# Last rows of a mixture of experts added by one-hot products instead of a scatter, and the final sums of three terms split over two engines

**Profiler page.** The page is one execution under the profiler, slowest core; times in us unless marked ns, Lnnn a source line. Parts: engine busy times, 40 slices in busy tenths (PEclk is TensorE's granted clock), DMA queues, the critical chain, the costliest instruction groups (busy, mean ns, idle before and its releaser), DMA issues.

```text
span 1619.3 us, 18550 instructions
## 1 busy us (share of the span) xinstructions
PE 1454.1 (90%) x7000; PEld 1019.8 (63%) x7000; DVE 681.6 (42%) x1298; ACT 370.3 (23%) x659; POOL 374.3 (23%) x412
## 2 busy tenths in 40 slices
PE   6848999995999999999988999898899999999980
PEld 4527888884888888878866676676444444444430
DVE  3336666463543414316246777767311111111114
ACT  3322222221432222221322232232211111111110
POOL 1001111110221523325311432323312222222210
PEclk8988999996998999998999999999999999999995
DMA  6967333534421101101110430245689999999968
GB/s 214 377 227 182 82 101 85 131 98 137 130 72 58 52 0 40 39 27 33 59 32 27 175 105 20 79 150 197 251 309 394 399 392 400 398 392 398 400 237 317
DMA packets 121300, 292.17 MB, mean 180 GB/s; under 512 B 19201, under 2 KB 36609, under 8 KB 121217
## 3 DMA queue, kind: packets, MB, share of 16 engines
q1 hardware_dynamic: 96368, 240.44, 41.8%
q10 hardware_dynamic: 17680, 33.82, 5.5%
q0 software_dynamic: 7168, 16.78, 4.2%
HBM read 240.41 MB, written 50.59 MB: 180 GB/s over the span
## 4 chain that ended last, share of the span: by engine, by line
PE 53%; DVE 7%; SPq 7%; DMA 5%; issue 2%; POOL 2%; ACT 1%; POOLq 0%; DVEq 0%; ACTq 0%
PE sc L1424 7%; PE tb L102 5%; PE acc L102 5%; PE acc L104 5%; PE acc L103 5%; PE tb L104 4%; PE tb L103 4%; PE acc L1445 3%; PE acc L1402 3%; SPq L977 3%; SPq L980 2%; PE sc L102 2%; PE sc L104 2%; PE sc L103 2%; PE acc L1398 2%
## 5 line engine op out<-in xcount | busy, mean ns | idle before, releaser
L1112 POOL TENSOR_TENSOR f_h_lo<-f_h,f_h_hi 128x512 fp32r<-128x512 f32 x64 | 83.1, 1298 | 312.9 <-ACT f_h_hi L1547 312.9
L1851 DVE TENSOR_TENSOR e_h<-e_sg,sc 128x384 f32<-128x384 f32 x32 | 17.7, 555 | 240.8 <-PE sc L1424 240.8
L1760 DVE TENSOR_TENSOR f_h<-f_relu 128x512 f32<-128x512 f32 x64 | 53.5, 836 | 135.0 <-ACT f_relu L1543 129.9
L102 PE MATMUL tb<-f_xt_hi,up_hi 128*128 128x512 f32 x256 | 105.9, 414 | 3.2 <-DVE a_kbd L1791 2.2
L103 PE MATMUL tb<-f_xt_hi,up_lo 128*128 128x512 f32 x256 | 103.9, 406 | 0.0
L104 PE MATMUL tb<-f_xt_lo,up_hi 128*128 128x512 f32 x256 | 103.8, 406 | 0.0
L102 PE MATMUL acc<-dn_hi,f_h_hi 128*128 128x512 f32 x256 | 100.1, 391 | 0.2 <-POOL f_h_lo L1112 0.2
L104 PE MATMUL acc<-dn_lo,f_h_hi 128*128 128x512 f32 x256 | 99.7, 389 | 0.0
L103 PE MATMUL acc<-dn_hi,f_h_lo 128*128 128x512 f32 x256 | 99.6, 389 | 0.0
L1445 PE MATMUL acc<-e_wd,e_ht 128*64 128x512 f32 x384 | 89.5, 601 | 8.1 <-DVE e_ht L1854 8.1
L97 POOL TENSOR_TENSOR e_carriers<-ident 1x1 f32<-1x1 f32 x64 | 23.8, 372 | 311.0 <-ACT e_y L1617 307.1
(11 more groups left out here) (243 smaller groups left out, 3304.2 us busy)
## 6 DMA issues: line engine op xcount, KB each, us to landing
e_wg<-in_L_ffn_w_gate SPq DMA_DIRECT2D x64, 768.0 KB, 19.1
e_wu<-in_L_ffn_w_up SPq DMA_DIRECT2D x64, 768.0 KB, 21.3
e_wd<-in_L_ffn_w_down SPq DMA_DIRECT2D x64, 768.0 KB, 20.2
v_hi_d<-f_v2hi ACTq DMA_DIRECT2D x16, 512.0 KB, 4.6
v_lo_d<-f_v2lo ACTq DMA_DIRECT2D x16, 512.0 KB, 6.2
a_v_hi<-v_hi_d SPq DMA_DIRECT2D x16, 512.0 KB, 6.6
a_v_lo<-v_lo_d SPq DMA_DIRECT2D x16, 512.0 KB, 10.0
o_parts<-sums_d SPq DMA_DIRECT2D x16, 512.0 KB, 7.7
```

What stands on the lines that cost most here:

```text
L102: pe.matmul(out, l_hi, r_hi, start=first, stop=False)
L1112: pool.tensor_tensor(h_lo[:, c % 2, :], h_f[:, :], h_hi[:, c % 2, :].bitcast(F32), ALU.subtract)\
L1760: dve.tensor_tensor(h_f[:, :], relu[:, :], relu[:, :], ALU.mult).then_inc(h_done, 1)
```

**Old kernel.**

| what | value |
|---|---|
| time, median of 3 runs | 1614.25 us |
| the profiled execution's own time | 1621.11 us |
| its span | 1619.3 us |
| mean granted TensorE clock | 0.952 |
| DMA in 1540 to 1576 us | 246 GB/s, 69% busy |
| DMA in 1564 to 1576 us | 26 GB/s, 19% busy |
| DMA in 1576 to 1619 us | 299 GB/s, 84% busy |
| TensorE busy in 1576 to 1619 us | 0.00 us |
| VectorE busy in 1576 to 1619 us | 19.60 us, 16 instructions |
| loads of `sums_d` at the end | 16 of 512 KB |
| stores of the output | 8 of 512 KB |

**Task.**

```python
x_ec = xf[tok_ec]                                   # 64 experts x 64 slots of gathered tokens
g = jax.nn.silu(jnp.einsum('ech,ehi->eci', x_ec, w_gate))
u = jnp.einsum('ech,ehi->eci', x_ec, w_up)
y = jnp.einsum('eci,eih->ech', g * u, w_down)
contrib = (y * w_ec[..., None]).reshape(-1, h)
combined = jnp.zeros_like(xf).at[tok_ec.reshape(-1)].add(contrib)
sg = jax.nn.silu(xf @ w_sh_gate)
su = xf @ w_sh_up
combined = combined + sg * su @ w_sh_down
...
x = x + _L1_ffn_ref(_layernorm(x, axis=-1), ...)
```

**Modification.** The rows of the last two pairs (LATE = 2) are no longer scattered. ScalarE writes them scaled and rounded to `late_hi`, VectorE writes what the rounding lost to `late_lo`, and VectorE makes for each of the two pairs a 128 x 2048 table of ones and zeros (slot by token). For each block of 128 tokens (`fin`, 16 of them) TensorE multiplies the table with both parts of both pairs, four products of 128x512, into one of four PSUM banks. SyncE starts to load `sums_d` when the scatter of pair 29 (counted from 0) has landed, into sixteen buffers of their own, the last two groups after pair 30's down product. GpSimd adds `rxt` to the second half of a group, VectorE adds that to the first half (`mix`, 8 of them), and then for each block the product in PSUM (`fin`); each block is stored by itself, in sixteen stores of 256 KB.

```diff
@@ -586,7 +586,8 @@
 NSLOT = 7
-PARTS = 3
+LATE = 2
+GROUPS = NT // 2
 NRING = 5
...
@@ -740,7 +741,12 @@
             unit += 1
-        plan += [("ht", q)] + ([("xg", q + 1)] if q + 1 < QS else []) + [("ey", q)]
+        plan += [("hot", 0)] if q == QS - LATE else [("mix", 0)] if q == QS - 1 else []
+        plan += [("ht", q)] + ([("xg", q + 1)] if q + 1 < QS else [])
+        plan += [("hot", 1)] if q == QS - LATE else [("mix", 1)] if q == QS - 1 else []
+        plan.append(("ey", q))
+    for n in range(GROUPS):
+        plan += [("fin", 2 * n), ("fin", 2 * n + 1)] + ([("mix", n + 2)] if n + 2 < GROUPS else [])
     assert unit == len(units)
...
@@ -845,8 +851,13 @@
     carriers = at("e_carriers", 153.5, [1, 2 * QS])
-    parts = at("o_parts", 16, [P, PARTS, 2, 2, D])
-    total = at("o_total", 64, [P, PARTS, 2, D])
+    one_hot = at("o_onehot", 16, [P, LATE, T // NE, NE], F32R)
+    part = [[at(f"o_part{n}_{j}", kb, [P, 2, D]) for j, kb in enumerate(kbs)] for n, kbs in enumerate((
+        (82, 86), (90, 94), (98, 102), (106, 110), (114, 154), (32, 36), (126, 130), (134, 138)))]
+    late_hi = at("o_yhi", 122, [P, LATE, D], F32R)
+    late_lo = [at("o_ylo0", 150, [P, D], F32R), at("o_ylo1", 146, [P, D], F32R)]
+    sixty_four, late_tok = at("o_sixty_four", 144.25, [P, T // NE]), at("o_tok", 144.375, [P, LATE])
+    late_shift = at("o_shift", 144, [P, LATE, T // NE])
...
@@ -920,14 +931,16 @@
...
         gu_ld = semaphores(*(f"e_gu_ld{s}" for s in range(NSLOT)))
...
         gathered = semaphores(*(f"e_gathered{i}" for i in range(3)))
-        part_ld = semaphores(*(f"o_part_ld{i}" for i in range(PARTS)))
-        out_stored = semaphores(*(f"o_stored{i}" for i in range(PARTS)))
+        part_ld = semaphores(*(f"o_part_ld{n}" for n in range(GROUPS)))
+        (out_stored,) = semaphores("o_stored")
...
@@ -961,6 +974,8 @@
             return dram[first_row + n * 2 * P:first_row + (n + 1) * 2 * P, :].rearrange("(g p) d -> p g d", p=P)
+
+        late_banks = (sc[:, 0, :], sc[:, 1, :], tb[:, 0, :], tb[:, 1, :])
...
@@ -1087,22 +1102,23 @@
                         load_down(x)
-                elif kind == "e_up":
+                elif kind == "e_up" and 2 * u[1] + NSLOT < NE:
                     sp.wait_ge(u_full, u[1] + 1)
...
                             load_gate_up(x)
-                elif kind == "ey":
+                elif kind == "ey" and 2 * u[1] + NSLOT < NE:
                     sp.wait_ge(y_full, u[1] + 1)
...
                             load_down(x)
-            sp.wait_ge(scattered, QS * 16)
-            for n in range(NT // 2):
-                if n >= PARTS:
-                    sp.wait_ge(added, 2 * (n - PARTS + 1))
+            sp.wait_ge(scattered, (QS - LATE) * 16)
+            sp.wait_ge(u_full_s, len(UNITS) - ST)
+            for n in range(GROUPS):
+                if n == 6:
+                    sp.wait_ge(y_full, QS - 1)
                 for j in range(2):
-                    sp.dma_start(parts[:, n % PARTS, j, :, :], group(sums_d, n, j * ROWS)).then_inc(part_ld[n % PARTS], 16)
+                    sp.dma_start(part[n][j][:, :, :], group(sums_d, n, j * ROWS)).then_inc(part_ld[n], 16)
...
@@ -1192,6 +1208,7 @@
                     pool.wait_ge(out_done, 6)
+                    pool.wait_ge(shift_in, 2)
                     pool.wait_ge(xn_stored[0], NT // 2 * 16)
...
@@ -1199,12 +1216,18 @@
                         pool.wait_ge(a_stored[st], NB * 16)
-                elif kind == "ey":
+                elif kind == "ey" and u[1] < QS - LATE:
                     q = u[1]
...
                         gather(q + 3)
+                elif kind == "mix":
+                    n = u[1]
+                    pool.wait_ge(part_ld[n], 32)
+                    pool.wait_ge(u_act, by("gd", len(UNITS)) if n // 2 == LAST else by("gd", len(UNITS) - ST))
+                    pool.tensor_tensor(part[n][1][:, :, :], part[n][1][:, :, :],
+                                       rxt[n // 2][:, n % 2 * 2:n % 2 * 2 + 2, :], ALU.add).then_inc(mixed_pool, 1)
...
@@ -1435,8 +1458,11 @@
                 pe.wait_ge(ht_copied, q + 1)
-                if q >= 1:
+                if 1 <= q <= QS - LATE:
                     pe.wait_ge(y_done, q)
+                elif q == QS - 1:
+                    pe.wait_ge(late_done, 1)
+                    pe.wait_ge(lo_made, 1)
                 for j in range(2):
...
@@ -1445,6 +1471,20 @@
                 mm.then_inc(y_full, 1)
+
+            def late_rows(t):
+                out = late_banks[t % 4]
+                if t >= 4:
+                    pe.wait_ge(summed, t - 3)
+                for i in range(LATE):
+                    if t == 0:
+                        pe.wait_ge(hot_made, i + 1)
+                        pe.wait_ge(late_done, i + 1)
+                        pe.wait_ge(lo_made, i + 1)
+                    rows = one_hot[:, i, 2 * t:2 * t + 2, :].rearrange("p a c -> p (a c)")
+                    pe.matmul(out, rows, late_hi[:, i, :], start=(i == 0), stop=False)
+                    mm = pe.matmul(out, rows, late_lo[i][:, :], start=False, stop=(i == LATE - 1))
+                mm.then_inc(late_full, 1)
...
@@ -1501,6 +1541,8 @@
                     expert_down(u[1])
+                elif kind == "fin":
+                    late_rows(u[1])
...
@@ -1614,12 +1656,16 @@
                         act.wait_ge(scattered, (n - 1) * 16)
-                    act.activation(y[:, n % 2, :], yb, ACT.Copy, scale=slot_weight[:, n:n + 1]).then_inc(y_done, 1)
-            for n in range(NT // 2):
-                act.wait_ge(added, 2 * (n + 1))
-                act.dma_start(group(d["out"], n, 0), total[:, n % PARTS, :, :]).then_inc(out_stored[n % PARTS], 16)
-            for i in range(PARTS):
-                act.wait_ge(out_stored[i], 16 * len(range(i, NT // 2, PARTS)))
+                    if n < QS - LATE:
+                        act.activation(y[:, n % 2, :], yb, ACT.Copy, scale=slot_weight[:, n:n + 1]).then_inc(y_done, 1)
+                    else:
+                        act.activation(late_hi[:, n % 2, :], yb, ACT.Copy, scale=slot_weight[:, n:n + 1])\
+                            .then_inc(late_done, 1)
+                elif kind == "fin":
+                    t = u[1]
+                    act.wait_ge(summed, t + 1)
+                    act.dma_start(d["out"][t * P:(t + 1) * P, :], part[t // 2][0][:, t % 2, :]).then_inc(out_stored, 16)
+            act.wait_ge(out_stored, NT * 16)
...
@@ -1728,9 +1774,15 @@
                     r = slice(j * CAP, (j + 1) * CAP)
+                    dve.tensor_copy(late_tok[r, :], tok_f[:, NE - 2 * LATE + j::2]).then_inc(shift_in, 1)
                     dve.tensor_copy(tok_gather[r, :], gat_f[:, j::2]).then_inc(out_done, 1)
...
                     dve.tensor_copy(slot_weight[r, :], tabs[:, 1, j::2]).then_inc(out_done, 1)
+                dve.tensor_scalar(sixty_four[:, :], eid[:, 0:T // NE], float(NE), None, ALU.mult).then_inc(shift_in, 1)
+                dve.wait_ge(shift_in, 3)
+                for i in range(LATE):
+                    dve.tensor_tensor(late_shift[:, i, :], late_tok[:, i:i + 1].to_broadcast([P, T // NE]),
+                                      sixty_four[:, :], ALU.subtract).then_inc(shift_done, 1)
...
@@ -1852,16 +1904,29 @@
                     dve.tensor_copy(ht[:, :, :].rearrange("p t c -> p (t c)"), tb[:, 1, 0:IT * P]).then_inc(ht_copied, 1)
-            for n in range(NT // 2):
-                dve.wait_ge(part_ld[n % PARTS], 32 * (n // PARTS + 1))
-                if n >= PARTS:
-                    dve.wait_ge(out_stored[n % PARTS], 16 * (n // PARTS))
-                dve.tensor_tensor(total[:, n % PARTS, :, :], parts[:, n % PARTS, 0, :, :], parts[:, n % PARTS, 1, :, :],
-                                  ALU.add).then_inc(added, 1)
-                dve.wait_ge(added, 2 * n + 1)
-                dve.tensor_tensor(total[:, n % PARTS, :, :], total[:, n % PARTS, :, :],
-                                  rxt[n // 2][:, n % 2 * 2:n % 2 * 2 + 2, :], ALU.add).then_inc(added, 1)
-
+                elif kind == "hot":
+                    i = u[1]
+                    dve.wait_ge(y_full, QS - LATE)
+                    dve.wait_ge(shift_done, LATE)
+                    dve.tensor_tensor(one_hot[:, i, :, :], eid[:, :].unsqueeze(1).to_broadcast([P, T // NE, NE]),
+                                      late_shift[:, i, :].unsqueeze(2).to_broadcast([P, T // NE, NE]), ALU.is_equal)\
+                        .then_inc(hot_made, 1)
+                elif kind == "ey" and u[1] >= QS - LATE:
+                    n, i = u[1], u[1] - (QS - LATE)
+                    dve.wait_ge(late_done, i + 1)
+                    dve.scalar_tensor_tensor(out=late_lo[i][:, :], in0=yb, scalar=slot_weight[:, n:n + 1],
+                                             in1=late_hi[:, i, :].bitcast(F32), op0=ALU.mult, op1=ALU.subtract).then_inc(lo_made, 1)
+                elif kind == "mix":
+                    n = u[1]
```

(15 more changed lines are left out.)

**Estimate beforehand.** The tail was taken to be bound by VectorE's sums: from 1578.3, 19 us to 1597.3, plus a 3.3 us store, ending near 1600.6 instead of 1619.3. Taking 18.7 us off 1614.25 gave 1595.5 us, 8 in 10 between 1589 and 1603.

**Outcome.** New time over old: 0.9918, so faster.

| | before | changed |
|---|---|---|
| time, median of 17 runs each | 1619.85 us (1612.54 to 1626.23) | 1604.01 us (1601.41 to 1613.12) |
| ratio of the times | | 0.9918, 95% interval 0.9901 to 0.9935 |
| span of the profiled execution | 1619.3 us | 1603.3 us |
| last down product ends, ScalarE begins to scale its rows | 1575.43 us | 1576.01 us |
| from there to the end (the tail) | 43.9 us | 27.3 us |

The kernel is faster by 0.8%, which is 13.3 us (10.5 to 16.0) of the 1619.85; the two medians are 15.8 us apart. The three runs of before that were known at first had a median of 1614.25, the fourth lowest of the seventeen.

The account below looks back on a forecast made before the run.

Parts of the forecast that it names:

- The point of action: Tail behind the last expert pair, 42.8 us from the last scatter: TensorE idle; scatter, loads, VectorE's sums and stores wait in turn.
- TensorE's 64 products: In the tail, after the last rows are scaled and split near 1577.2: pitch of 0.23 us, 14.7 us added.
- the 1588 of the forecast: 8.4 MB of loads follow the weights from about 1563 at 340 GB/s and land near 1588 us.
- The one-hot tables and first mixed sum: On VectorE ahead of transposes' copies in the last two pairs: tables some 2.5 us each, up to 2 us of delay.
- all traffic ends near 1600: DMA in the tail: with loads following the weights without a pause at 340 GB/s, all traffic ends near 1600 us.
- VectorE's 19 us: Tail: 16 sums of 128x512 (11 us) and six of 128x1024 (7.4 us), 18.4 us, 19 with gaps, from near 1578.3.
- the end at 1600.6: End of the span: VectorE's sums end at 1597.3, the last store adds 3.3 us; 1600.6 instead of 1619.3 us.
- the likeliest case: The expected outcome: 18.7 us off the median, 1595.5 us; chance 0.90 of faster by over 0.5%.
- Contention between GpSimd and VectorE: In the tail, doubles the sums while products and sums start late; part of the way to 1620 us; slower had chance 0.03.
- the way to a slower kernel: Early loads stall in-order engines, first groups land 10 us late, VectorE holds the last pair's copy, sums double: 1620 us; slower 0.03.
- GpSimd's eight sums: Sums of 128x1024 at twice 1.3 us: 21 us from about 1567, ending at 1588, ahead of their use.
- The absolute time: Whole kernel: 18.7 us off the median of 1614.25 us gives 1595.5 us, 8 times in 10 between 1589 and 1603.

**Why the prediction was right in direction and wrong in the time.**

**Main cause of the measured outcome.** The kernel is 0.8% faster, 13.3 us (10.5 to 16.0), because the loads of the sums no longer wait for the last two scatters: they run behind the weights under the last two expert pairs, where DMA moved 26 GB/s before and 387 GB/s after. The tail from the last down product to the end shrank from 43.9 to 27.3 us. With the loads put back behind the last down product, and all else as changed but for the first two mixed sums, which go back with them, it was 38.7 us, and the kernel took 1619.16 us, 0.9995 of the kernel before (0.9966 to 1.0024). So 11.4 us of tail come with the early loads. The other 5.2 us lie near the 5.8 us by which the loads no longer wait for the last scatter, but the times did not resolve them, and no run separates that wait from the rest of the change.

**The point of action: right.** The forecast said that only the tail matters, that early loads fit into a stretch where DMA was idle, and that TensorE's 64 products cost little. The loads had landed by about 1587 us, near the 1588 of the forecast. The products were issued 0.23 us apart as forecast, and VectorE, not TensorE, set the pace: TensorE waited for its four PSUM banks, 1.2 us for each group.

**The one-hot tables and first mixed sum, "up to 2 us of delay": smaller there.** The tables took 2.29 us each and held no copy back, nor did the first mixed sum (VectorE sat idle for 0.35 and 0.39 us before the copies behind them); the last rows were reached 0.6 us later than before, within what separates two executions. The delay came at another place, where the second mixed sum, of 3.38 us, held the last rows' low part back by 1.0 us.

**DMA, "all traffic ends near 1600": not a limit.** In the last 13.3 us DMA was 53% busy. With 4.2 MB of the loads left out the tail shrank by only 1.9 us, to 25.4, and that by the way GpSimd's sums then lie against VectorE's.

**The step that failed: VectorE's 19 us and the end at 1600.6.** Two terms of the sum were mis-sized: this one, and the median that the saving was taken off (further down), which is the larger part of the error. The sums of 128x1024 were sized at 1.23 us, as they ran in the kernel before, where GpSimd had no sums at that time. Beside GpSimd they took 2.2 us, one even 3.38, and VectorE's stretch was 21.1 us and ended at 1600.5 instead of 1597.3. Two errors partly cancelled, by luck: with GpSimd's sums left out the same stretch took 16.8 us, because neighbouring small sums start only 0.60 us apart, so the work was sized 2.2 us too large and the collision (4.3 us there, 1.0 at the low part, 5.3 in all, from the tails of 27.3 and 22.0 us) was left out of the likeliest case. "Contention between GpSimd and VectorE" was named only as part of the way to a slower kernel. GpSimd's eight sums took 23.5 us instead of 21, as each took 2.35 us alone and up to 3.38 beside VectorE's; they started 1.6 us later than forecast and ended at 1592.4 instead of 1588.

So the end came at 1603.3 instead of 1600.6: 1.1 us for the later start, 2.1 for the longer stretch, and 0.5 less for the last store (2.8 us instead of 3.3).

The times of single sums fit two engines that take turns, not two that share. GpSimd's sum of 1574.34 ends at 1576.70, and VectorE's, started at 1574.41, ends 1.1 us later, at 1577.79. GpSimd's of 1582.34 ends at 1585.72, VectorE's of 1584.58 at 1586.80, again 1.1 us later; and GpSimd's next, started at 1585.67, ends at 1589.04, 2.2 us behind that. In the steady part each group costs 3.33 us against 2.33 us when GpSimd is silent. The Trainium skill says so: its page "SBUF — State Buffer", section "Who interferes with whom", calls the contention for the ports that the two engines share an exclusive lock, and has a VectorE instruction with two SBUF inputs contend with a GpSimd instruction that reads SBUF, and one with at most one SBUF input, outside the 2-port modes, not contend. This trace agrees on both: 2208 against 1218 ns with two SBUF inputs, 676 against 680 ns with one in PSUM. At the measured 1.0 us more for each, the four large sums of the stretch that ran beside GpSimd would have put the forecast of the end some 4 us later, near 1604.6 (an estimate from 3.33 less 2.33 us), and past the measured 1603.3, as the small sums were sized too large.

**The absolute time.** 1595.5 us was 18.7 us off a median of 1614.25 from three runs; measured were 1604.01 us and, for the kernel before in seventeen runs, 1619.85. Of the 8.5 us of error 5.6 are that median and 2.9 the saving (15.8 between the medians, 18.7 forecast). The range of 1589 to 1603 did not hold both together, and the time lay 1 us above it. The same saving taken off 1619.85 us would have given 1601.1, inside that range; that the three runs lay low was chance, but the profiled execution's own 1621.11 us stood beside them as a sign of it.

**What stays open.** The ratio's 13.3 us is below the 16.6 us by which the tails of two single profiles differ, and its interval ends at 16.0. Whether the change costs a microsecond or two ahead of the tail the runs do not tell.

**What to carry to other kernels.**

When loads wait only for the last few of many updates, take those few out of the chain and add them another way: the gain is the DMA idle time that the loads now fill, and it is read from the rate of DMA in the stretches ahead of the tail. Before work goes from VectorE to GpSimd beside it, price both as taking turns wherever VectorE reads two inputs from SBUF: here 7.5 us of work taken off gave 2.2 us of tail. Take a saving off a median of many runs and not of three, whose spread goes into the range, and use the distance of starts, not the recorded length, for short instructions in a row (0.60 against 0.68 us here).

**What the runs showed of the hardware that was not expected.**

A sum that waits for the other engine is recorded as busy, not as idle: VectorE's 2.2 us count as busy time with no idle before them, and only the comparison with 1.21 us behind 1592.4 us gives the wait away.

GpSimd's sum of 128x1024 took 2.35 us alone, 1.9 times VectorE's 1.22. The Trainium skill, "GPSIMD Engine Reference", section "Elementwise — side-by-side cycle accounting", gives 4497 ns for an fp32 add of 2048 elements, half of which (2.25 us, an estimate) agrees.

The profiled executions differ mostly in the first 400 us, where these kernels are all alike. The windows of two of them, first with late loads and then with GpSimd's sums left out:

```profile
0.00:200.00 200.00, 150.57 (x666) 106.42 (x667) 83.73 (x173) 54.51 (x112) 18.20 (x21) 0.85 0.65 203
```

```profile
0.00:200.00 200.00, 150.08 (x719) 112.21 (x720) 90.74 (x184) 57.63 (x117) 19.24 (x22) 0.91 0.69 214
```

Both run the same instructions there, at granted clocks of 0.85 and 0.91, and the slower has done fewer of them. In the six profiled executions, of six kernels, the first relu of the feed-forward stage started between 408.5 and 420.8 us, the first unit of the shared expert between 1133.8 and 1145.3, and from there to the scaling of the last rows all took 438.5 to 440.5 us. So a difference of 5 us in the tail is lost in the spread of the times and has to be read in a profile.
